# One product for queries and keys, one for the second bias, and a new order of four engines in a vision tower

## The diff under test

Queries and keys come from one product (64 columns of each instead of 128 and 128). VectorE multiplies that product by a table of cosines and, read with neighbours swapped, by a table of sines, then adds the two for keys and for queries. The gates are written a second time into columns 96 to 111 of the transposed tile, so that one product with a 128 x 128 matrix adds the second bias for both images. In the output product of the retention the local part no longer waits for the carried state. TensorE, VectorE, ScalarE and GpSimd get a new order in the loop; the last two experts of a turn move into the next body, and `gelu` waits for the buffer that it overwrites by a count on every expert (`w2_done`).

```diff
-        qk_t, wv_t = body_t[:, K_QK:K_QK + 256], ...
+        qk_t, wv_t = body_t[:, K_QK:K_QK + 2 * D], ...
...
+        def experts(h):
+            return h + 1 if h < 8 else 8 + (h - 8) // 2 + 1
...
             # gpsimd
             for f in range(1, LAST + 2):
-                n, m, q = f + 1, f + 3, f + 4
-                if is_turn(n):
-                    rsqrt(1, n)
-                if f == 1:
-                    adds(4, 3, 9)
-                adds(q, 1, 5)
-                if is_turn(m, 1):
-                    rsqrt(0, m)
-                adds(q, 5, 9)
+                if is_turn(f + 1):
+                    rsqrt(1, f + 1)
+                adds(f + 3, 7, 9)
+                adds(f + 4, 1, 4)
+                if is_turn(f + 3):
+                    rsqrt(0, f + 3)
+                adds(f + 4, 4, 7)
...
             # scalar
             def gelu(f, s):
-                act.wait_ge(hid_ps, upto(f, 16, s + 1, 8))
+                h = hidden(f, s)
+                act.wait_ge(hid_ps, h + 1)
+                if h > 7:
+                    act.wait_ge(w2_done, experts(h - 8))
...
+                if is_turn(n):
+                    pz_out(n)
+                if is_turn(f - 1, 1):
+                    gelu(f - 1, 15)
                 gelus(0, 2)
+                if is_turn(t):
+                    z_out(t)
+                gelus(2, 4)
                 if is_turn(n):
                     square(1, n)
-                gelus(2, 8)
+                gelus(4, 5)
+                if is_turn(f - 1, 1):
+                    y_out(f - 1)
+                gelus(5, 8)
                 if is_turn(n):
                     f1_high(n)
-                gelus(8, 10)
-                if is_turn(n):
-                    f2_high(n)
-                gelus(10, 12)
+                gelus(8, 11)
                 if is_turn(t):
+                    kt_out(t)
                     qt_out(t)
-                    kt_out(t)
-                gelus(12, 16)
                 if is_turn(m):
                     square(0, m)
                 if is_turn(n):
+                    f2_high(n)
+                gelus(11, 14)
+                if is_turn(n):
                     f2_out(n)
-                if is_turn(t):
-                    pz_out(t)
-                if is_turn(m):
-                    z_out(m)
-                if is_turn(f):
-                    y_out(f)
+                gelus(14, 15)
...
             # tensor
-            def q_mm(t):
+            def qk_mm(t):
                 pe.wait_ge(z_sb, t + 1)
                 pe.wait_ge(h2_done, t)
-                qk_mm(t, 0).then_inc(q_ps, 1)
-
-            def k_mm(t):
-                pe.wait_ge(q_mul, t + 1)
-                qk_mm(t, P).then_inc(k_ps, 1)
+                for c in range(chunks(t)):
+                    cols = slice(c * C, c * C + C)
+                    for b in range(batches(t)):
+                        half = slice(D * b, D * b + D)
+                        last = pe.matmul(mb[:, b, cols], z_t[half, cols], qk_t[half, :], start=True, stop=True)
+                last.then_inc(qk_ps, 1)
...
             # pz_mm: first all local products, then
+                pe.wait_ge(u_done, t)
             # and the products with the carried state
...
             # w2_mm, e == 0
-                    for b in range(nb):
-                        rows = P if nb == 2 else D
-                        pe.matmul(y[0:rows, 0:w], b2_t[:, b * P:b * P + rows], f2_t[f % 2][:, b * NT:b * NT + w],
-                                  start=b == 0, stop=False)
+                    pe.matmul(y[0:D * nb, 0:w], b2_t[:, 0:D * nb], f2_t[f % 2][:, 0:w], start=True, stop=False)
...
             # the loop after (before: see the listing)
+                w1(0, 2)
+                if is_turn(n):
+                    at_mm(n)
+                if is_turn(t):
+                    z_mm(t)
+                w1(2, 5)
+                if is_turn(t):
+                    qk_mm(t)
+                w2(f - 1, 6, 8)
+                w1(5, 8)
+                if is_turn(f - 1):
+                    yt_mm(f - 1)
+                w1(8, 11)
+                if is_turn(n):
+                    gt_mm(n)
+                w2(f, 0, 3)
+                if is_turn(t):
+                    kt_mm(t)
+                    qt_mm(t)
+                if is_turn(n):
+                    gate_mm(n)
+                w1(11, 14)
+                if is_turn(t):
+                    score_mm(t)
+                w2(f, 3, 6)
+                if is_turn(t):
+                    pe.wait_ge(gate_read, n + 1)
+                    du_mm(t)
+                if is_turn(n):
+                    f2_mm(n)
+                w1(14, 15)
+                if is_turn(t):
+                    pz_mm(t)
+                w1(15, 16)
...
             # vector
+            def spin(t):
+                dve.wait_ge(qk_ps, t + 1)
+                lo = place(t) * NT
+                ps = mb[:, 0:2, :]
+                dve.tensor_tensor(cosm[:, :, :, :].rearrange("p b c k -> p b (c k)"), ps,
+                                  cos_t[:, lo:lo + NT].unsqueeze(1).broadcast_to([P, 2, NT]), ALU.mult).then_inc(cos_mul, 1)
+                swapped = bass.AP(ps.tensor, ps.offset + 1, [ps.ap[0], [NT, 2], [2, NT // 2], [-1, 2]])
+                sines = sin_t[:, lo:lo + NT].rearrange("p (k r) -> p k r", r=2)
+                dve.tensor_tensor(sinm[:, :, :, :].rearrange("p b c (k r) -> p b (c k) r", r=2), swapped,
+                                  sines.unsqueeze(1).broadcast_to([P, 2, NT // 2, 2]), ALU.mult).then_inc(sin_mul, 1)
+
+            def fold(t, dst, lo, done):
+                one, two = (m[:, :, :, lo:lo + D].rearrange("p b c d -> p c b d") for m in (cosm, sinm))
+                dve.tensor_tensor(dst[:, :, :, :], one, two, ALU.add).then_inc(done, 1)
...
             # gates
-                step(dve.tensor_copy(aux[:, 0:n, 10:18], left))
-                dve.tensor_copy(aux[:, 0:n, 18:26], left).then_inc(gated, 1)
+                twice = aux[:, 0:n, 10:26].rearrange("p c (r e) -> p c r e", r=2)
+                ins = dve.tensor_copy(twice, left.unsqueeze(2).broadcast_to([P, n, 2, E]))
+                if t > 0:
+                    step(ins)
+                    there = aux[:, :, 32:48].rearrange("p (c b) (r e) -> p c b r e", b=2, r=2)[:, :, 0]
+                    second = left.rearrange("p (c b) e -> p c b e", b=2)[:, :, 1, :]
+                    ins = dve.tensor_copy(there, second.unsqueeze(2).broadcast_to([P, CPT, 2, E]))
+                ins.then_inc(gated, 1)
...
             # the loop after (before: see the listing)
+                if is_turn(n):
+                    attended(n)
+                    dve.wait_ge(h2_done, n + 1)
+                    norm_centre(1, h2[n % 3], n)
+                muls(f + 4, 1, 2)
+                if is_turn(n):
+                    carried(n)
+                    norm_sum(1, n)
+                if is_turn(t):
+                    spin(t)
+                if is_turn(n):
+                    dve.wait_ge(gt_ps, n)
+                    norm_scale(1, n, z2tok)
+                if is_turn(f - 1):
+                    finish(f - 1)
+                if is_turn(t):
+                    k_fold(t)
+                    q_fold(t)
+                if is_turn(m):
+                    dve.wait_ge(pool_sum, pool_adds(m))
+                    norm_mean(0, h1[m % 3], m)
+                if is_turn(n):
+                    f1_low(n)
+                if is_turn(m):
+                    norm_sub(0, h1[m % 3], m)
+                muls(f + 4, 2, 4)
+                if is_turn(m):
+                    norm_sum(0, m)
+                if is_turn(n):
+                    gates(n)
+                if is_turn(t):
+                    probs(t)
+                    states(t)
+                muls(f + 4, 4, 5)
+                if is_turn(m):
+                    norm_scale(0, m, ztok[m % 2])
+                muls(f + 4, 5, 6)
+                muls(f + 5, 0, 1)
```

More of the change, by code:

```diff
@@ L34, with build @@
 K_CONV1, K_CONV2, K_BN, K_CB2, K_SEL, K_HEAD = 0, 32, 160, 165, 166, 168
-K_QK, K_WV, K_TABC, K_CAUSAL, K_WG, K_BG, K_ORDER, K_BODY = 0, 256, 320, 448, 576, 584, 592, 600
-def build(nc, x, xs, cls, head, bodyk, w1hi, w1lo, w2, b2, tabq, tabk, out):
+K_QK, K_WV, K_CAUSAL, K_WG, K_BG, K_ORDER, K_BODY = 0, 128, 192, 320, 328, 336, 344
+def build(nc, x, xs, cls, head, bodyk, w1hi, w1lo, w2, b2, tabcos, tabsin, out):
     ctx = ExitStack()
@@ L54, in build @@
         body_t = sb("body_t", [P, K_BODY])
-        qk_t, wv_t = body_t[:, K_QK:K_QK + 256], body_t[:, K_WV:K_WV + D]
-        tabc_t, causal_t = body_t[:, K_TABC:K_TABC + 2 * D], body_t[:, K_CAUSAL:K_CAUSAL + C]
+        qk_t, wv_t = body_t[:, K_QK:K_QK + 2 * D], body_t[:, K_WV:K_WV + D]
+        causal_t = body_t[:, K_CAUSAL:K_CAUSAL + C]
         wg_raw, bg_t, order_t = (body_t[:, k:k + E] for k in (K_WG, K_BG, K_ORDER))
@@ L63, in build @@
         w2_t = sb("w2_t", [P, E * D])
-        b2_t = sb("b2_t", [P, 2 * P], F32R)
```

(162 more changed lines are left out.)

64 lines of the change are left out of this document (10 added, 54 removed).

## What the kernel has to compute

```python
# 1. tokens: a 3x3 convolution whose 9 weights are computed for every pixel
y = relu(batchnorm(einsum('oc,bchw->bohw', conv1_w, x) + conv1_b))      # 16 channels
wdyn = einsum('ok,bkhw->bohw', conv2_w, y) + conv2_b                    # 9 weights
h = einsum('bckhw,bkhw->bchw', unfold(x), wdyn)                         # 4 x 4096 x 64
h = concat([cls_tok, h])                                                # 4097 tokens
# 2. retention with rotary positions, on z = layernorm(h)
Q = xpos_rope(z @ W_Q); K = xpos_rope(z @ W_K, downscale=True); V = z @ W_V
#    xpos_rope: r1 = (x1*cos - x2*sin)*scale, r2 = (x1*sin + x2*cos)*scale
#    on the pairs of neighbours x1 = x[0::2], x2 = x[1::2]
h = h + einsum('bnm,bmv->bnv', einsum('bnd,bmd->bnm', Q, K) * GAMMA**(n-m) * (n >= m), V)
# 3. 8 experts, the best 2 by gate for each token, on x = layernorm(h)
mask = one_hot(top_k(x @ Wg + bg, 2)).sum(-2)
y = einsum('teh,ehd->ted', gelu(einsum('td,edh->teh', x, W1) + b1), W2) + b2
h = h + einsum('ted,te->td', y, mask)
```

## Baseline

| what | before |
|---|---|
| time, median of 3 runs | 547.0 us (545.99 to 547.73) |
| the profiled execution's own time | 549.41 us |
| its span in the trace | 547.5 us |
| TensorE matmuls (PE) busy | 492.9 us, 90% |
| VectorE (DVE) busy | 395.3 us, 72% |
| ScalarE (ACT) busy | 267.5 us, 49% |
| GpSimd (POOL) busy | 204.2 us, 37% |
| chain that ended last, by engine | PE 40%, DVE 35%, POOL 14%, issue 8% |

### One profiled run, no edit

The page is one execution under the profiler, slowest core; times in us unless marked ns, Lnnn a source line. Parts: engine busy times, 40 slices in busy tenths (PEclk is TensorE's granted clock), DMA queues, the critical chain, the costliest instruction groups (busy, mean ns, idle before and its releaser), DMA issues.

```text
span 547.5 us, 8901 instructions
## 1 busy us (share of the span) xinstructions
PE 492.9 (90%) x3498; PEld 300.9 (55%) x3498; DVE 395.3 (72%) x751; ACT 267.5 (49%) x498; POOL 204.2 (37%) x151
## 2 busy tenths in 40 slices
PE   4588569838999999999999999999999999999996
PEld 0325346525565656565656565656565757575552
DVE  0378485399898888888888898988888886663510
ACT  2321124313464646565656464646464656564663
POOL 1010100246646464645455554546464644110100
PEclk9997959967999999999999999999999999999999
DMA  8795001010111111111102020202020001000010
GB/s 301 230 414 172 1 1 60 1 61 0 61 20 56 25 48 33 39 42 25 55 15 67 8 73 3 78 1 80 1 80 1 20 1 20 2 20 1 20 20 19
DMA packets 26325, 29.77 MB, mean 54 GB/s; under 512 B 22284, under 2 KB 22540, under 8 KB 25644
## 3 DMA queue, kind: packets, MB, share of 16 engines
q1 hardware_dynamic: 25852, 28.78, 16.9%
q10 hardware_dynamic: 432, 0.43, 0.2%
HBM read 24.41 MB, written 4.79 MB: 53 GB/s over the span
## 4 chain that ended last, share of the span: by engine, by line
PE 40%; DVE 35%; POOL 14%; issue 8%; ACT 1%; DMA 1%; POOLq 0%; DVEq 0%; ACTq 0%
DVE prod L865 9%; PE yb L641 9%; POOL st L265 7%; POOL h L273 7%; PE zb L623 6%; PE zb L624 5%; DVE ztok L845 4%; DVE f_t L884 3%; PE mb L604 3%; DVE km L891 3%; PE mb L481 2%; PE mb L498 2%; PE mb L684 2%; PE zb L684 2%; DVE qr L901 2%
## 5 line engine op out<-in xcount | busy, mean ns | idle before, releaser
L273 POOL TENSOR_TENSOR h<-h,prod 128x512 f32<-128x512 f32 x91 | 125.1, 1375 | 104.1 <-DVE prod L865 96.4
L362 ACT ACTIVATE hid<-zb 128x512 f32<-128x512 f32 (+1 forms) x264 | 136.8, 591 | 44.9 <-PE zb L624 44.9
L641 PE MATMUL yb<-hid,w_t 128*64 128x512 f32 (+1 forms) x528 | 131.2, 603 | 0.0
L623 PE MATMUL zb<-f_t,w_hi 128*128 128x512 f32 (+1 forms) x264 | 114.1, 433 | 0.9 <-ACT hid L362 0.9
L265 POOL TENSOR_TENSOR st<-st,neghalf 128x8 f32<-128x8 f32 (+1 forms) x34 | 53.6, 1579 | 162.7 <-DVE st L839 162.7
L624 PE MATMUL zb<-f_t,w_lo 128*128 128x512 f32 (+1 forms) x264 | 104.0, 394 | 0.0
L865 DVE TENSOR_TENSOR prod<-xt,wd 128x768 f32<-128x768 f32 x96 | 91.1, 993 | 0.0
L623 PEld LDWEIGHTS zb<-f_t,w_hi 128*128 128x128 f32 x264 | 50.0, 189 | 29.8 <-ACT hid L362 16.0
L641 PEld LDWEIGHTS yb<-hid,w_t 128*64 128x64 f32 x528 | 31.7, 137 | 44.1 <-issue 29.9
L624 PEld LDWEIGHTS zb<-f_t,w_lo 128*128 128x128 f32 x264 | 50.4, 191 | 6.1 <-issue 0.2
L498 PE MATMUL mb<-body_t,z_t 64*128 64x128 f32 x516 | 43.3, 310 | 3.0 <-DVE qm L891 1.5
(11 more groups left out here) (123 smaller groups left out, 657.3 us busy)
## 6 DMA issues: line engine op xcount, KB each, us to landing
xt<-xs SPq DMA_DIRECT2D x16, 792.0 KB, 4.3
out<-o_t SPq DMA_DIRECT2D x32, 128.0 KB
ximg<-x SPq DMA_DIRECT2D x2, 1024.0 KB, 7.4
ximg<-x SPq DMA_DIRECT2D x1, 2048.0 KB, 8.7
tabq_t<-tabq SPq DMA_DIRECT2D x1, 1792.0 KB, 13.9
tabk_t<-tabk SPq DMA_DIRECT2D x1, 1792.0 KB, 17.6
wd<-wdd SPq DMA_DIRECT2D x8, 144.0 KB, 3.1
wdd<-wsb SPq DMA_DIRECT2D x4, 144.0 KB
```

Of the source, the lines that this page charges most:

```text
L273: pool.tensor_tensor(acc, prod[:, 0] if a == 1 else acc, prod[:, a], ALU.add).then_inc(pool_sum, 1)
L362: act.activation(hid[:, s % 8, 0:w], zb[hidden(f, s) % 3][:, 0:w], ACT.Gelu).then_inc(hid_sb, 1)
L623: pe.matmul(z[:, 0:w], w1_hi[:, we], f1_t[f % 2][:, cols], start=True, stop=False)
L641: last = pe.matmul(y[D * b:D * b + D, 0:w], w2_t[:, e * D:e * D + D], hid[:, (nb * e + b) % 8, 0:w], start=False, stop=e == E - 1)
```

## A guess before measuring

TensorE's instructions were taken to bound the turn almost alone: 28.07 - 1.4 - 0.7 = 26.0 us. Fourteen turns at 2.1 us gave 29 us, plus 1 us for the bias: 547 - 30 = 517 us, range 507 to 531.

## Timing with the edit

The edit saved 2.7% of the run time.

The kernel takes 532.25 us (median of 4, 530.38 to 534.04), before 547.37 us; the ratio is 0.973, 95% interval 0.968 to 0.978. It is faster by 15.1 us where 30 were forecast. The timed runs of the changed kernel fall near 530.4 and near 534.0; the trace is of one of the lower kind, so differences between the two traces (18.9 us) are a little larger than the medians' difference.

What follows compares the result with a forecast made beforehand.

Steps and rivals of the forecast that it cites:

- TensorE loses 1.4 us of work and about 0.7 us of waiting: In each repeating turn, TensorE sheds the keys' product (1.16 us), one bias product (half of 0.63) and 0.7 us idle.
- VectorE has 24.6 us of work and fits below 26: In each turn, VectorE, with two rotary products and 0.2 us more gate copy, stays below TensorE's turn of about 26.
- A turn of 28.07 us: Old kernel's repeating turn of 512 positions, read between the same GpSimd power at 280.16 and 308.23 us.
- The start stays nearly as it is: The kernel's start, with its loads and the convolution, was to keep nearly its old time.
- The way to the other side: Swapped reading costs 1.24 us more, VectorE keeps 3.6 us waiting: turn 29.4 us, 566 us in all; slower: chance 0.09.

## Afterwards

### Why the prediction failed

The forecast was 517 us, from 507 to 531, by a turn that falls from 28.07 to 26.0 us; measured were 532.25 us and a turn that fell from 27.7 to 27.2. The direction held, the size was half: the eleven repeating turns gave 6.2 us together where 11 x 2.1 = 23 us were forecast, and 8.5 us that were not forecast came from the start.

**The main cause.** VectorE became the bound of the repeating turn, because it stands still behind GpSimd's tap adds for 3.6 us of each turn. With the adds cut to an eighth (the rest of the sums left out), and nothing else changed, the new kernel took 493.2 us instead of 532.3, its turn 24.69 us instead of 27.16, and VectorE was busy 22.2 us of a turn instead of 25.8. With each add replaced by a fill of the same 512 columns it took 493.0 us. The adds cut to an eighth in the old kernel, where VectorE stood still for 1.5 us a turn, brought its turn only from 27.7 to 26.9 us.

**"TensorE loses 1.4 us of work and about 0.7 us of waiting": the sum held, its parts did not.** With the adds cut to an eighth in both kernels, the change takes 2.2 us off a turn (26.89 to 24.69), against 2.1 forecast. But there TensorE is busy in the whole turn before and after, so none of it is waiting: the removed products come to 1.1 and 0.16 us, and 0.7 us comes from rows that follow four transposes sooner. That the sum agrees is in part luck. In the real kernel TensorE's waiting did not fall by 0.7 us but rose, from 0.76 to 2.07 us a turn, nearly all of it (2.06) before the transposes of the gates, which VectorE delivers too late for it. Nor does TensorE's work count there any more: a spare product that lengthens each turn by 1.79 us without the adds moved the time only from 532.3 to 533.8 us with them, within the intervals.

**"VectorE has 24.6 us of work and fits below 26": the step that failed.** It took busy time for work. Of the 23.8 us that VectorE was busy in an old turn, 1.5 were standing still, which the trace counts as running: the scaling `ztok` took 1.74 us where the same operation takes 0.69 elsewhere in the same turn. That long row was read, and put down to GpSimd's power ahead of it. And the sum had no term for the standing still to grow. The new order, which packs VectorE almost without gaps, lets the adds meet both folds (the additions that make up the rotated keys and queries), the second norm's scaling and the gates. Own work 22.2 us and standing still 3.6 make 25.8, and with the gaps that are left 27.2. Which of the orders did it is settled only in part: GpSimd's old order put back gave 536.3 us, so it isn't GpSimd's. That it is VectorE's is read from the traces; no run put VectorE's old order back.

**A turn of 28.07 us: read from an odd one.** All others of the old kernel's eleven repeating turns take 27.71 to 27.73 us; in the one chosen VectorE's output sum waited 0.66 us where it waits 0.31 in the others. That put both levels, before and after, 0.35 us too high; the forecast gain is what was taken off, and did not change by it.

**"The start stays nearly as it is": wrong, in the change's favour.** The retention sum of turn 3 came 8.5 us earlier, more than the eleven turns behind it gained together (6.2 us). 5.6 us of it were there by turn 1, where one product for queries and keys and both rotations stand in place of product, rotation, product, rotation. (The stretch to turn 1 varies: it lasted 55.9 to 57.9 us in the traces of the new kernel and its variants, and 61.8 and 62.2 us in those of the old.) That reading is argued from the traces and wasn't tried alone. Without this gain, which was luck for the forecast, the miss would have been larger.

**The way to the other side:** a swapped reading at twice the cost didn't come, the multiplication took 1214 ns with neighbours swapped and without. The other half, a VectorE that becomes the bound, did come, but not by the 3.6 us of waiting that this rival let it keep: its waiting fell to 0.58 us a turn, and the standing still took its place.

### What to carry to other kernels

An engine's busy time is not its work: compare each row with the same shape elsewhere in the trace, and where an operation takes twice as long, look at what the neighbour engine does in those microseconds. Before two engines are packed more tightly, list which VectorE operations have both inputs in SBUF, and see which of them will lie beside GpSimd's adds; a sum with an input in PSUM and a reduction took no longer beside an add here (0.68 and 0.67 us), so such operations are what to put there. Work taken from the bound engine pays only down to the next engine's turn, standing still included, and turns that lack one stage (here the last two, in which the taps run out) show in the same trace what the rest would do without it.

### What the hardware showed

- An add of 128 x 512 on GpSimd takes 1.27 us, and a VectorE operation with two SBUF inputs that comes up while it runs waits for its end: 0.68 us became up to 1.76, and a step of the gates 0.22 became 1.31. A reduction beside an add took its usual 0.67 us. The opposite holds too: an add that came up beside the tap products, whose inputs are both in SBUF, took 1.94 us. A fill of the same 128 x 512 took 0.53 us and stopped nothing.
- Reading PSUM with each pair of neighbours swapped, by a step of -1, takes VectorE no longer than reading it in order: 1214 ns for 128 x 1024.
